# Reordering the last feed-forward's first half around the end of the second attention in a two-layer transformer kernel

## The diff under test

The first half of the feed-forward (tiles 0 and 1) is placed differently in the list of tasks. The quantizing of its input ends two `T` earlier; `XT 0` goes before the last two `PV`; `GU 0`, `GV 0` and seven of eight steps of `FQ 0` go before `OT 1`; `GU 1`, `GV 1`, the end of `FQ 0` and `TR 0` come right behind `OT 1`. For tiles 0 and 1 silu is made from a tangent: ScalarE gives tanh(gate/2), VectorE multiplies (tanh + 1) by the gate, and then by half the up product. The table for silu is loaded after `GU 1`, not before the last `PV`. `GU`, `GV` and `TR` get two banks of their own, out of the three that they shared with the scores, which leaves the `T` of the last pair of heads a ring of three banks instead of five. Two of the four `T` that are left over go ahead of the last `M`. The clock-keeping before `XT 1` has 20 matmuls instead of 24.

```diff
+    def full_tail(self, behind):
+        s, g, last = self.tiles - 1, self.groups - 1, len(self.units) - 1
+        turned = [[("T", s * self.per + i, u) for i in range(self.per)] for u in range(last + 1)]
+        assert [task[0] for task in behind] == ["T"] * len(behind)
+        order = [*behind[:2], ("M", s), *behind[2:], *turned[0]]
+        for u in range(1, last + 1):
+            order += [*turned[u], ("PV", g, u - 1)]
+        return order + [("PV", g, last), ("OT", g)]
...
-                self.shared["clock"].keep(pe, self.shared["pv"], 24 * BANK)
+                self.shared["clock"].keep(pe, self.shared["pv"], 20 * BANK)
...
-        if kind == "GU":
+        if kind == "GU" and k < self.HB:
+            nc.scalar.activation(self.silu[:, k, :], slot.bank[:, 0:DE], ACT.Tanh, scale=0.5)\
+                .then_inc(sem["tanh_ready"], 1)
+        elif kind == "GU":
             nc.scalar.activation(self.silu[:, k, :], slot.bank[:, 0:DE], ACT.Silu).then_inc(slot.read, 1)
...
+            if k < self.HB:
+                dve.wait_ge(sem["tanh_ready"], k + 1)
+                nc.vector.scalar_tensor_tensor(self.silu[:, k, :], self.silu[:, k, :], 1.0, gate.bank[:, 0:DE],
+                                               ALU.add, ALU.mult).then_inc(gate.read, 1)
+                gate.wait_read(dve)
+                slot.wait_ready(dve)
+                nc.vector.scalar_tensor_tensor(self.hid[:, k, :], self.silu[:, k, :], 0.5, slot.bank[:, 0:DE],
+                                               ALU.mult, ALU.mult).then_inc(slot.read, 1)
...
-    at = c_tasks.index(("M", L1.tiles - 1)) + 1
-    c_tasks[at:at] = norm[0][:sized]
-    at = len(c_tasks) - 1 - c_tasks[::-1].index(("T", L1.heads - 1, len(L1.units) - 1))
-    c_tasks[at:at] = norm[0][sized:]
-    at = c_tasks.index(("OT", 1))
-    c_tasks[at:at] = [("XT", 0)]
-    c_tasks += [("GU", 0), *norm[1][0:2], ("GV", 0), norm[1][2], ("GU", 1), norm[1][3], ("GV", 1)]
-    first = [hidden[t][n] for n in range(Quantizer.STEPS) for t in range(2)]
-    for step in norm[1][4:]:
-        c_tasks += [step, first.pop(0)]
-    c_tasks += [first[0], ("XT", 1), ("GU", 2), *first[1:], ("GV", 2), ("GU", 3)]
+    insert(("M", L1.tiles - 1), norm[0][:sized])
+    insert(("T", heads - 2, last - 1), norm[0][sized:])
+    insert(("T", heads - 1, last), [("XT", 0)])
+    c_tasks[-1:] = [("GU", 0), ("GV", 0), *hidden[0][:-1], c_tasks[-1]]
+    c_tasks += [norm[1][0], ("GU", 1), *norm[1][1:4], ("GV", 1), hidden[0][-1], ("TR", 0), norm[1][4]]
+    first = list(hidden[1])
+    for step in norm[1][5:]:
+        c_tasks += [step, *first[:1]]
+        first = first[1:]
+    c_tasks += [("XT", 1), ("GU", 2), ("GV", 2), ("GU", 3), ("GV", 3), ("TR", 1)]
     second = [hidden[t][n] for n in range(Quantizer.STEPS) for t in (2, 3)]
-    c_tasks += [("GV", 3), ("TR", 0), ("TR", 1)] + second[:14] + [("DN", 0)] + second[14:]
-    c_tasks += [("TR", 2), ("TR", 3), ("DN", 1), ("X", 0), ("X", 1)]
+    c_tasks += [*second[:4], ("DN", 0), *second[4:], ("TR", 2), ("TR", 3), ("X", 0), ("DN", 1), ("X", 1)]
...
-                       ("MC", "KB", "S", "GU", "GV", "TR"), layers),
+                       ("MC", "KB", "S"), layers),
+                 Slots(banks[:, 0:FP4_BANKS, :], sem("fp4_made"), [sem(f"fp4_bank{n}_read") for n in range(FP4_BANKS)],
+                       ("GU", "GV", "TR"), layers),
...
-                if (kind, *k) == ("PV", L1.groups - 1, TB - 1):
+                (fp4 if kind in FP4_KINDS else C).scalar(act, kind, *k)
+                if (kind, *k) == ("GU", Fp4Phase.HB - 1):
                     preload(3, ACT.Silu)
-                (fp4 if kind in FP4_KINDS else C).scalar(act, kind, *k)
```

More of the change, by code:

```diff
@@ L29 @@
 BANK = 512
-S_BANKS, T_BANKS = 3, 2
-RING = S_BANKS + T_BANKS
+S_BANKS, T_BANKS, FP4_BANKS = 3, 2, 2
 class Attention:
@@ L53, in __init__ @@
         self.scale = 1.0 / math.sqrt(self.dk)
+        self.more_banks = range(0 if causal else FP4_BANKS, S_BANKS)
         self.keep = {"HT": (22 if causal else 38) * BANK, "M": (3 if causal else 4) * BANK, "KB": (5 if causal else 2) * BANK, "K": 2 * BANK, "Q": BANK,
@@ L108, in tasks @@
             order.append(("MP", s))
-        return order + (self.causal_tail(behind) if self.causal else
-                        [("M", self.tiles - 1)] + self.merge(behind, self.second(self.tiles - 1)))
+        return order + (self.causal_tail(behind) if self.causal else self.full_tail(behind))
+    def full_tail(self, behind):
[6 more added lines that the diff above has]
+        return order + [("PV", g, last), ("OT", g)]
     def causal_tail(self, behind):
@@ L389, in transposed_bank @@
     def transposed_bank(self, n):
-        banks, last = self.shared["banks"], self.transposed(self.att.heads - self.att.per, 0)
+        att, banks = self.att, self.shared["banks"]
+        last, ring = self.transposed(att.heads - att.per, 0), T_BANKS + len(att.more_banks)
         if n < last + T_BANKS:
             return banks[:, S_BANKS + n % T_BANKS, :], n + 1 - T_BANKS
-        j = (n - last) % RING
-        return banks[:, S_BANKS + (last + j) % T_BANKS if j < T_BANKS else j - T_BANKS, :], n + 1 - RING
+        j = (n - last) % ring
+        return banks[:, S_BANKS + (last + j) % T_BANKS if j < T_BANKS else att.more_banks[j - T_BANKS], :], n + 1 - ring
     def head_keys(self, h):
@@ L1020, in __init__ @@
         self.sem = {n: sem(f"f_{n}") for n in (
-            "chain", "stored")}
+            "chain", "stored", "tanh_ready")}
     def slot(self, *task):
@@ L1148, in vector @@
         if kind == "GV":
[L1149 to L1153, removed]
+            slot, gate = self.slot(kind, k), self.slot("GU", k)
+            if k < self.HB:
[6 more added lines that the diff above has]
+                                               ALU.mult, ALU.mult).then_inc(slot.read, 1)
+            else:
+                gate.wait_read(dve)
+                slot.wait_ready(dve)
+                nc.vector.tensor_tensor(self.hid[:, k, :], self.silu[:, k, :], slot.bank[:, 0:DE], ALU.mult)\
+                    .then_inc(slot.read, 1)
         if kind == "TR" and k == TB - 1:
@@ L1205, in adaln_two_layers, with insert @@
     hidden = [[("FQ", t, n) for n in range(Quantizer.STEPS)] for t in range(TB)]
-    at = c_tasks.index(("M", L1.tiles - 1)) + 1
     sized = Fp4Phase.NORM + Quantizer.SIZE
-    c_tasks[at:at] = norm[0][:sized]
-    at = len(c_tasks) - 1 - c_tasks[::-1].index(("T", L1.heads - 1, len(L1.units) - 1))
-    c_tasks[at:at] = norm[0][sized:]
-    at = c_tasks.index(("OT", 1))
-    c_tasks[at:at] = [("XT", 0)]
-    c_tasks += [("GU", 0), *norm[1][0:2], ("GV", 0), norm[1][2], ("GU", 1), norm[1][3], ("GV", 1)]
-    first = [hidden[t][n] for n in range(Quantizer.STEPS) for t in range(2)]
-    for step in norm[1][4:]:
-        c_tasks += [step, first.pop(0)]
-    c_tasks += [first[0], ("XT", 1), ("GU", 2), *first[1:], ("GV", 2), ("GU", 3)]
+    def insert(after, new):
+        at = c_tasks.index(after) + 1
+        c_tasks[at:at] = new
+    heads, last = L1.heads, len(L1.units) - 1
+    insert(("M", L1.tiles - 1), norm[0][:sized])
[7 more added lines that the diff above has]
+        first = first[1:]
+    assert not first
+    c_tasks += [("XT", 1), ("GU", 2), ("GV", 2), ("GU", 3), ("GV", 3), ("TR", 1)]
     second = [hidden[t][n] for n in range(Quantizer.STEPS) for t in (2, 3)]
-    c_tasks += [("GV", 3), ("TR", 0), ("TR", 1)] + second[:14] + [("DN", 0)] + second[14:]
-    c_tasks += [("TR", 2), ("TR", 3), ("DN", 1), ("X", 0), ("X", 1)]
+    c_tasks += [*second[:4], ("DN", 0), *second[4:], ("TR", 2), ("TR", 3), ("X", 0), ("DN", 1), ("X", 1)]
     FP4_KINDS = ("F1", "XT", "GU", "GV", "FQ", "TR", "DN", "X")
```

## The program it belongs to

```python
def fp4_quant_dequant(x):          # blocks of 16 along the last dim
    scale = maximum(max(abs(xb)) / 6.0, 1e-12)
    idx = searchsorted(_MID, abs(xb / scale))
    return _GRID[idx] * sign(xb / scale) * scale
def fp4_linear(x, w): return einsum('bsk,nk->bsn', fp4_quant_dequant(x), fp4_quant_dequant(w))

h = _layernorm(x) * (1 + ca) + sa
x = x + ga * attention1(h)         # 8 heads of 16, values 128 wide, softmax over 512 keys
h = _layernorm(x) * (1 + cb) + sb
gate = fp4_linear(h, w_gate)       # 128 -> 352
y = fp4_linear(h, w_up)            # 128 -> 352
x = x + gb * fp4_linear(silu(gate) * y, w_down)
```

## The kernel as it stood

| | us |
|---|---|
| median of 3 runs | 240.46 (240.34 to 243.31) |
| the profiled execution's own time | 239.39 |
| its span on the slowest core (core 2) | 237.6 |
| spans of the eight cores | 233.1 to 237.6 |
| granted TensorE clock, mean, core 2 | 0.963 |
| busy on core 2: PE, DVE, ACT | 217.3, 155.0, 108.3 |

### Profiler output for the unedited kernel

How to read it: one execution, slowest core, us unless ns; L and a number is a source line. 1 busy time by engine, 2 the same in 40 slices (tenths; PEclk the granted TensorE clock), 3 DMA queues, 4 the chain that set the end, 5 groups by cost and what they waited for, 6 DMA issues and landing times.

```text
span 237.6 us, 3600 instructions; the slowest of 8 cores (233.1 to 237.6 us)
## 1 busy us (share of the span) xinstructions
PE 217.3 (91%) x1175; PEld 139.3 (59%) x1185; DVE 155.0 (65%) x483; ACT 108.3 (46%) x205; POOL 52.8 (22%) x68
## 2 busy tenths in 40 slices
PE   7998898989988898999999998999899998899894
PEld 3534575546644435888888888454545474275453
DVE  1458645757872673888986774954987745418983
ACT  2566648395765303524333333044078443731340
POOL 7100472213233326683640001220000001001000
PEclk9999659999999999999999999999999997997999
DMA  4798016000000072000000000000000000000001
GB/s 107 162 310 243 8 22 222 3 0 0 1 3 0 5 238 73 0 4 0 0 0 3 0 0 3 0 1 0 0 4 0 0 3 0 0 0 3 0 0 46
DMA packets 7072, 8.70 MB, mean 37 GB/s; under 512 B 2399, under 2 KB 5407, under 8 KB 7054
## 3 DMA queue, kind: packets, MB, share of 16 engines
q1 hardware_dynamic: 6334, 7.68, 11.2%
q10 hardware_dynamic: 720, 0.79, 1.4%
HBM read 8.20 MB, written 0.26 MB: 36 GB/s over the span
## 4 chain that ended last, share of the span: by engine, by line
PE 68%; ACT 12%; DVE 11%; issue 3%; DMA 2%; POOL 1%; another core or an unknown queue 0%; DVEq 0%; ACTq 0%; POOLq 0%
PE banks L776 14%; PE banks L793 9%; PE banks L499 7%; PE banks L233 7%; PE banks L517 6%; PE banks L481 6%; PE banks L463 4%; ACT a_pt L595 3%; PE banks L533 3%; ACT c_pt L595 2%; PE banks L485 2%; ACT head_keys L582 2%; DMA X<-in_x 2%; PE banks L525 1%; PE banks L1047 1%
## 5 line engine op out<-in xcount | busy, mean ns | idle before, releaser
L233 PE MATMUL banks<-zeros_bf 128*128 128x512 bf16 x165 | 41.8, 397 | 2.2 <-POOL zeros_bf L1407 1.4
L650 DVE CUSTOM_DVE_ANT_0 sums<-banks,mask 128x256 bf16<-128x256 f32 (+2 forms) x64 | 28.4, 488 | 13.3 <-PE banks L481 12.8
L481 PE MATMUL banks<-head_keys,qs 128*128 128x512 f32 (+2 forms) x96 | 36.4, 419 | 0.4 <-issue 0.4
L499 PE MATMUL banks<-qs,head_keys 128*128 128x512 f32 (+2 forms) x96 | 32.2, 391 | 4.1 <-ACT a_pt L595 1.7
L233 PEld LDWEIGHTS banks<-zeros_bf 128*128 128x128 bf16 x172 | 16.6, 102 | 21.2 <-issue 5.2
L499 PEld LDWEIGHTS banks<-qs,head_keys 128*128 128x128 f32 x96 | 17.0, 197 | 17.1 <-ACT a_pt L595 7.2
L595 ACT ACTIVATE a_pt<-banks 128x384 f32<-128x384 f32 (+1 forms) x48 | 23.6, 533 | 6.5 <-PE banks L499 5.9
L834 ACT ACTIVATE moe_silu<-banks 128x512 f32<-128x512 f32 (+1 forms) x24 | 14.1, 595 | 24.2 <-PE banks L776 21.0
L653 DVE TENSOR_REDUCE c_negmax<-banks 128x1 f32<-128x512 f32 x32 | 20.8, 685 | 5.9 <-PE banks L481 5.8
L793 PEld LDWEIGHTS banks<-w,moe_hid 128*128 128x128 f32 (+1 forms) x192 | 22.6, 191 | 1.8 <-issue 0.9
L481 PEld LDWEIGHTS banks<-head_keys,qs 128*128 128x128 f32 x96 | 17.7, 198 | 9.8 <-issue 7.5
(11 more groups left out here) (216 smaller groups left out, 322.4 us busy)
## 6 DMA issues: line engine op xcount, KB each, us to landing
w_raw<-in_W1T SPq DMA_DIRECT2D x2, 704.0 KB, 7.2
w_raw<-in_W2T SPq DMA_DIRECT2D x2, 704.0 KB, 10.0
w<-in_W3T SPq DMA_DIRECT2D x2, 512.0 KB, 12.1
wv_wide<-in_Wv SPq DMA_DIRECT2D x1, 512.0 KB, 4.4
bv_wide<-in_bv SPq DMA_DIRECT2D x1, 512.0 KB, 5.2
a_pt<-in_wmod ACTq DMA_DIRECT2D x1, 384.0 KB, 9.2
w<-in_W3T SPq DMA_DIRECT2D x1, 384.0 KB, 13.2
X<-in_x SPq DMA_DIRECT2D x1, 256.0 KB, 4.1
```

The costliest lines, as they stand in the source:

```text
L233: self.nc.tensor.matmul(bank[:, 0:n], self.zeros[:, 0:P], self.zeros[:, 0:n], start=True, stop=True)
L481: last = nc.tensor.matmul(bank[:, c:c + att.keys(q)], qs[:, s, q * P:(q + 1) * P], self.head_keys(h)[:, 0:att.keys(q)], start=True, stop=True)
L499: last = nc.tensor.matmul(bank[:, c:c + S - first], self.head_keys(h)[:, kb * P:(kb + 1) * P], qs[:, s, first:S], start=True, stop=True)
L650: last = nc.vector.tensor_tensor_reduce(sums, bank[:, c:c + keys], sh["mask"][:, S - keys:S], 1.0, LOWEST, ALU.add, ALU.max, top)
```

## A guess before measuring

The prediction took one chain through three engines as the bound, VectorE carrying it from reciprocal to second turning; +1.7 - 0.8 made it 0.9 us slower, less a little for overlap: 241.1 us, range 239.0 to 242.6.

## Measured

The kernel now needs 0.97% more time.

| | before | after |
|---|---|---|
| median | 240.73 us (6 runs, 239.51 to 243.31) | 242.88 us (6 runs, 242.48 to 245.19) |
| ratio, 95% interval | 1 | 1.0097 [1.0062, 1.0133] |
| profiled execution's time, span of its slowest core | 239.39, 237.6 us (core 2) | 242.49, 240.8 us (core 1) |
| busy PE, DVE, ACT on that core | 217.3, 155.0, 108.3 us | 220.1, 156.8, 108.8 us |
| mean granted clock on it | 0.963 | 0.950 |

The kernel is 2.1 to 2.3 us slower, under 2%, but clearly.

The account below looks back on a forecast made before the run.

Parts of the forecast that it names:

- OT starts 1.1 us later, the reciprocal 1.7 us later: Around the second `OT`: start about 211.0, end 214.6 us, 1.1 us later; VectorE's reciprocal at 215.2 instead of 213.49.
- The part that was priced: Before `OT`: table load removed, at most 1.28 us gained; TensorE adds turning 0.44, wait 0.5, gate 0.86, up about 0.6.
- two exponentials ahead of `M` fill some of ScalarE's wait but delay `M` as much: about zero: Before `OT`: two exponentials fill part of ScalarE's 6.16 us wait but delay `M` equally, net about zero.
- The early hidden tile holds the reciprocal: VectorE's first hidden tile, about 4.8 us from the gate, stands ahead of the reciprocal, costing 1.7 us.
- 8.9 us from the reciprocal to the second turning instead of 9.7, a gain of 0.8: VectorE's stretch from reciprocal to turning of the second half: estimated 8.9 us instead of 9.7, 0.8 gained.
- the terms named for it: Behind the reciprocal on VectorE: 1.02 us wait goes, two quantizing steps move away, tangent form adds a 0.52 us product.
- the way to a faster time: First hidden tile done before `OT` ends, second turning not waiting for clock-keeping matmuls: about 1.5 us gained, 239.0 us.
- The 14.4 us behind the turning keep their work and order: From the second half's turning to the end, 223.19 to 237.6 us: 14.4 us with work and order unchanged.
- The loss is put on the gate and up product and the hidden tile ahead of OT (1.7 us lost, 0.8 gained): Work placed before `OT` delays the reciprocal 1.7 us; the stretch behind it gains 0.8; net 0.9 us slower.

## Review

### Why the prediction was right in direction and too small in size

The forecast was 241.1 us, within 239.0 to 242.6; measured were 242.88 us and a ratio of 1.0097 [1.0062, 1.0133]. "Within 2%" and "slower" held; the time lies 0.3 us above the range, and the loss is over twice the one forecast.

**Main cause.** The change leaves TensorE idle ahead of the matmuls on zeros that are meant to keep its clock (2.2 us on six cores, 3.5 us on two), since it puts the turning of the first hidden tile in front of them and that tile's last quantizing step comes late. The clock falls to 0.50 and the 20 zero matmuls take 6.17 us, where the kernel before needed 5.34 us for 24 on six of its cores. TensorE is then busy until 225.99, while VectorE had the second half's input ready at 224.42: 1.57 us lost on the path, on all eight cores. With 12 zero matmuls instead of 20, and nothing else changed, the turning of the second half's input came 9.03 us behind the reciprocal instead of 10.55 on seven of eight cores, the mean of the cores' spans fell by 1.38 us, from 238.22 to 236.84 us (the kernel before: 236.41 us), and the kernel's ratio to the one before fell from 1.0097 to 1.0003 [0.9964, 1.0042]. With the turning of the first hidden tile moved behind the later products and 28 zero matmuls there was no idle time ahead of them, the 28 took 6.34 us at full clock, and the turning again came 9.03 us behind the reciprocal. The Trainium skill, in "TensorE: Matmul & The Clock Gate", section "What's actually happening", says that the throttled state is the default and activity releases it; the traces agree, with 0.50 behind every idle stretch of 2.2 to 4.1 us in this part of the kernels traced and 1.00 again some microseconds into the matmuls that followed.

Point by point:

- *OT starts 1.1 us later, the reciprocal 1.7 us later.* Too much. Against the first `OT` they came 0.49 and 1.16 us later on the slowest cores. The part that was priced held: from the first weighing of the last four heads to the second `OT` it took 7.68 us instead of 6.64, and about 1.05 us more on every core. The failed term is "two exponentials ahead of `M` fill some of ScalarE's wait but delay `M` as much: about zero". Against the first `OT` that weighing began 0.55 us sooner (203.45 - 193.59 = 9.86 us, before 203.21 - 192.80 = 10.41 us). On cores whose clock stayed at 1.00 behind the first `OT` it began 1.05 us sooner (8.32 us, before 9.37), and the second `OT` came no later than before, 16.0 us in both. No run moved these two exponentials alone; this is read from the traces.
- *The early hidden tile holds the reciprocal.* Right: `OT` ends at 214.73, the reciprocal starts at 215.44, 0.7 us late where I had 0.6.
- *8.9 us from the reciprocal to the second turning instead of 9.7, a gain of 0.8.* Near for VectorE, whose input was ready after 8.98 us, 0.66 us sooner than before, but partly by luck: the terms named for it (a wait of 1.02 us gone, two steps of 0.48 us moved away, a product of 0.52 us added) come to 1.46 us and not to 0.8. The 0.48 us is half of a pair of steps that overlap; the single wide steps ahead of the reciprocal take 0.52 or 0.53 us. Wrong as a step, since it took VectorE for the only engine that the turning waits for. The matmuls that keep the clock appear in the prediction only in the way to a faster time, and are priced at neither clock. This is the step that failed, by 1.57 us, and it turned a gain of 0.66 into a loss of 0.85.
- *The 14.4 us behind the turning keep their work and order.* Not quite: the diff moves `TR 0`, `DN 0` and `X 0` and takes a bank from the products, and the stretch takes 14.8 us (14.72 to 14.83 on the eight cores). Two banks instead of three for the gate and up products make each of the last two wait for a read: they start 0.81 and 0.67 us behind the product ahead of them instead of 0.59, 0.3 of the 0.4 us. No run changed this part alone; it is read from the traces.
- *The loss is put on the gate and up product and the hidden tile ahead of OT (1.7 us lost, 0.8 gained).* It costs about what it gives back. With the gate and up product and the hidden tile behind `OT` again the reciprocal came 1.33 us sooner and the input 1.31 us later behind it. The kernel then took 241.60 us, ratio 1.0062 [1.0024, 1.0101], less than the changed one: the zero matmuls had no idle time directly ahead of them, took 4.3 to 4.5 us and did not hold the turning.

The sum from rows: +0.49 to `OT`, +0.67 to the reciprocal, -0.66 to the quantized input, +1.51 until TensorE is free for it (its wait is 1.57 us where 0.06 us passed before), +0.40 behind the turning, 2.41 us in all, against 2.15 us between the medians. These are the slowest cores of one execution each; on cores with a full clock behind the first `OT` the first term is zero.

One thing stays open. With the idle time ahead of the zero matmuls gone and 28 or 26 of them, the turning came in time on every core, yet the kernels took 243.29 and 243.61 us. With 26, three of eight cores stood idle for 2.8 us ahead of the turning and lost 2.3 us behind it. With 28, in the one execution traced, the slowest core was 2.3 us late before the first `OT`, and nothing shows why the other executions were slow.

### What to carry to other kernels

A stretch of filler matmuls is real work on its engine: price it at both clocks and compare its end with the time at which the next real matmul could start. Before putting a task that waits in front of such a stretch, look up when its input comes, since the filler behind a gap can run at half clock (here for about half of its 6.17 us) and no longer hides in the wait. A chain shortened on one engine is only worth what the other engines of the next step let through.

### What the runs showed of the hardware

The granted clock fell late. In the changed kernel it stood at 1.00 during the 2.2 us of idleness and for about 1 us of matmuls behind it, and only then went to 0.50, so the work behind the gap paid, not the gap. With the turning of hidden tile 0 moved back and 20 zero matmuls, gaps of 2.6 to 4.1 us ahead of the turning came before a clock of 0.50 in the four products behind it, and the stretch to the end took 2.3 us more on all eight cores. With 28 zero matmuls, gaps of 0.6 to 1.0 us left the clock at 1.00. With 26, both happened in one execution: 2.77 us of idleness and a fallen clock on the three cores where the clock had been full just behind `OT`, and 1.4 us without a fall on the five others. With the gate and up product and the hidden tile back behind `OT`, the gap was 1.74 us on all eight cores; the clock fell on one and stayed on seven.

The same instructions met either clock. Behind the first `OT` it fell to 0.50 on four of eight cores in the kernel before, and their second `OT` came 0.8 to 1.05 us later than on the other four. On one core each of the changed kernel, run again, and of the kernel with 12 zero matmuls, it stayed down from behind the second `OT` through the idle time and most of the zero matmuls; the turning came 1.0 and 0.8 us later there than on the cores beside them. A fixed count of filler matmuls fills a fixed stretch only if the clock at its start is known, and here it differed from core to core.
